# An LSTM with residual: moving eleven loads of x behind the first seeds

## The edit

Of x's blocks 4 to 15, only block 4 stays behind Wh in SyncE's queue, with a semaphore of its own. Blocks 5 to 15 are issued behind the seeds of chunk 4, which is the fifth. VectorE waits for block 4 where it waited for all twelve, and for the other eleven ahead of the loop over blocks from 1.

```diff
+        s_x_next = sem("x_first_block_of_loops")
         s_x_rest = sem("x_rest")
...
-            for blk in range(SCALED, XRING):
-                load_x(blk, s_x_rest)
+            load_x(SCALED, s_x_next)
...
             for chunk in range(QUADS, FIRST + QUADS):
                 place_seeds(chunk, chunk % QUADS, chunk // QUADS * ST, s_seed_in)
+                if chunk == QUADS:
+                    for blk in range(SCALED + 1, XRING):
+                        load_x(blk, s_x_rest)
...
             evacuate(QUADS, 0, 0, PROJ_BANKS[0], unit_now[:, 0:1])
-            dve.wait_ge(s_x_rest, X_LOADED)
+            dve.wait_ge(s_x_next, 16)
...
             for first, end, parts in BLOCK_SEGMENTS:
+                if first == 1:
+                    dve.wait_ge(s_x_rest, X_LOADED - 16)
                 with dve.Fori(first, end) as blk:
```

## What the kernel has to compute

```python
xW = jnp.einsum('ntd,dg->ntg', x, Wx) + b          # (8, 512, 2048)
def step(carry, xw_t):
    prev_h, prev_c = carry
    a = xw_t + prev_h @ Wh
    i = jax.nn.sigmoid(a[:, :Hd])
    f = jax.nn.sigmoid(a[:, Hd:2 * Hd])
    o = jax.nn.sigmoid(a[:, 2 * Hd:3 * Hd])
    g = jnp.tanh(a[:, 3 * Hd:])
    next_c = f * prev_c + i * g
    next_h = o * jnp.tanh(next_c)
    return ((next_h, next_c), next_h)
...
x = x + hs
```

## Where the time went without the edit

| what | us |
|---|---|
| time, median of three runs | 1960.82 (1958.73 to 1961.88) |
| profiled execution's own time | 1964.48 |
| its span in the profile | 1962.7 |
| TensorE matmuls busy | 1439.0 (73%) |
| VectorE busy | 1404.1 (72%) |
| ScalarE busy | 946.7 (48%) |

### Profiler output for the unedited kernel

One profiled execution on the slowest core, in us unless ns is written; L12 is line 12 of the kernel. 1 busy time (PEld: TensorE's weight loads), 2 busy tenths in 40 slices (PEclk: granted clock), 3 DMA queues, 4 the chain that ended last, 5 costly groups with the idle time before them and its releaser, 6 DMA issues.

```text
span 1962.7 us, 156978 instructions
## 1 busy us (share of the span) xinstructions
PE 1439.0 (73%) x67598; PEld 1096.9 (56%) x67598; DVE 1404.1 (72%) x7858; ACT 946.7 (48%) x3846; POOL 1.2 (0%) x9
## 2 busy tenths in 40 slices
PE   3577777777777777777777777777777777777764
PEld 1455555555555555555555555555555555555554
DVE  7567777777777777777777777777777777776665
ACT  3344444444544544445445444444444444444444
POOL 0000000000000000000000000000000000000000
PEclk9799999999999999999999999999999999999999
DMA  7211111111111211111111111111111111111110
GB/s 262 80 35 44 40 46 43 52 45 43 43 43 43 53 43 43 43 43 44 52 43 46 40 37 42 44 37 44 37 37 46 40 37 47 36 35 49 39 28 11
DMA packets 79681, 93.78 MB, mean 48 GB/s; under 512 B 4760, under 2 KB 70296, under 8 KB 78496
## 3 DMA queue, kind: packets, MB, share of 16 engines
q1 hardware_dynamic: 79648, 93.36, 17.5%
HBM read 17.84 MB, written 8.39 MB: 13 GB/s over the span
## 4 chain that ended last, share of the span: by engine, by line
PE 52%; DVE 33%; ACT 7%; issue 6%; DMA 1%; SPq 1%; DVEq 0%; ACTq 0%
PE rec L348 52%; DVE products L766 9%; DVE turned L751 8%; ACT gates L523 7%; DVE summed L758 4%; DVE h_win L789 4%; DVE h_win L781 2%; DVE gates L774 2%; DVE h_now L782 2%; SPq L270 1%; DVE most_parts L647 1%; DVE wx_lo L591 0%; DMA x_rows<-in_x_dram 0%; DMA seeds<-staged 0%; DVE x_most L647 0%
## 5 line engine op out<-in xcount | busy, mean ns | idle before, releaser
L348 PE MATMUL rec<-wh_parts,h_win 128*32 128x128 f16 x65536 | 1013.3, 220 | 476.1 <-DVE h_win L789 467.4
L348 PEld LDWEIGHTS rec<-wh_parts,h_win 128*32 128x32 f16 x65536 | 937.6, 97 | 653.0 <-issue 649.0
L523 ACT ACTIVATE gates<-summed 128x64 f32<-128x64 f32 x1024 | 262.4, 256 | 512.1 <-DVE summed L758 512.1
L751 DVE STREAM_TRANSPOSE turned<-rec 128x128 f32<-128x128 f32 x1024 | 324.6, 317 | 162.6 <-PE rec L348 113.4
L537 ACT ACTIVATE b_raw_then_rows<-h_win 128x64 f16 (+1 forms) x512 | 249.0, 486 | 319.8 <-DVE h_win L789 319.5
L766 DVE SCALAR_TENSOR_TENSOR products<-gates 128x48 f32<-128x48 f32 x1024 | 208.7, 204 | 121.0 <-ACT gates L523 121.0
L481 ACT ACTIVATE rec<-seeds 128x128 f32 (+1 forms) x1026 | 273.0, 266 | 7.3 <-DVE seeds L742 7.3
L529 ACT ACTIVATE tanh_c<-gates 128x16 f32<-128x16 f32 x1024 | 212.1, 207 | 131.6 <-DVE gates L774 131.6
L758 DVE TENSOR_TENSOR summed<-turned 128x64 f32<-128x64 f32 x1024 | 228.6, 223 | 17.4
L781 DVE TENSOR_TENSOR h_win<-products,tanh_c 128x16 f16<-128x16 f32 x1024 | 180.1, 176 | 78.6 <-ACT tanh_c L529 73.8
L335 PE MATMUL p_proj<-wx_hi,xt_hi 128*128 (+1 forms) x500 | 195.8, 392 | 5.2 <-DVE wx_lo L591 5.2
(11 more groups left out here) (108 smaller groups left out, 355.3 us busy)
## 6 DMA issues: line engine op xcount, KB each, us to landing
seeds<-staged SPq DMA_DIRECT2D x512, 128.0 KB
x_rows<-in_x_dram SPq DMA_DIRECT2D x32, 256.0 KB
out_dram<-b_raw_then_rows SPq DMA_DIRECT2D x32, 256.0 KB
seeds<-in_L_cond_Wx_dram SPq DMA_DIRECT2D x4, 1024.0 KB, 14.0
seeds<-in_L_cond_Wh_dram SPq DMA_DIRECT2D x4, 1024.0 KB, 23.3
b_raw_then_rows<-in_L_cond_b_dram SPq DMA_DIRECT2D x1, 1024.0 KB, 18.3
h_rows<-in_cond_dram SPq DMA_DIRECT2D x1, 16.0 KB
```

Source lines behind the costliest of these rows:

```text
L348: m = nc.tensor.matmul(to[j * ROWS:(j + 1) * ROWS, :].rearrange("p (g f) -> p g f", g=GATES), window(win, k, q), by_gate(w)[:, k, :, q * C ...
L523: nc.scalar.activation(gates[cut][:, 0:GATES * GC], summed[cut][:, :], ACT.Tanh, scale=unit_reg).then_inc(s_gates[cut], 1)
L751: nc.vector.transpose(turned[u % 2][:, cut * GATES:(cut + 1) * GATES, :], rec[cut][:, 0:HALF].rearrange("p (g f) -> p g f", g=GATES)).then ...
```

## A guess before measuring

Where the change acts, the prediction took the first seeds, not the recurrence, to bound the kernel. 1960.8 us less 2.1 for earlier seeds plus 0.8 for slower code fetches gave 1959.5 us, range 1956.5 to 1963.0.

## On the chip

The kernel needs nearly the same time, 0.32% more.

The changed kernel takes 1966.01 us (median of seven runs, 1964.86 to 1967.76); the kernel before takes 1960.01 us beside it (seven runs, 1958.73 to 1961.88). The ratio is 1.0032, with a 95% interval of 1.0021 to 1.0044: slower by 6.0 us. The profiled execution after is one of the seven (1965.62 us, span 1963.8 us). That of before, 1964.48 us, lies above all seven of its kernel, and this turned out to matter.

What follows compares the result with a forecast made beforehand.

Steps and rivals of the forecast that it cites:

- The gain ends there: about 2.1 us: At VectorE's add of h0's product: it stops waiting for seeds and waits for TensorE's product instead, 68.4 - 66.3 us.
- The estimate beside it: First sixteen seed transfers: 2.1 MB at 160 GB/s take 13 us, landing by 62 to 64 us, ahead of h0's product.
- Some tenths of a us: TensorE's first code fetches in the first steps: each gap may grow this much behind x's packets, 0.8 us in all.
- The clock: First step's 3.63 us at half clock: may shorten a little if TensorE idles less; nothing was counted for it.
- The other side: Code fetches wait behind x: three gaps grow about 2.5 us each, 1966.2 us; slower by over 0.2% had chance 0.10.
- The blocks crossed from about 70 to 89 us, as forecast: First steps: the eleven blocks cross from about 71 to 90 us; the recurrence waits for none until block 1.

## Looking back

### Why the prediction was wrong

**The cause.** The change loses 6.0 us because the eleven blocks of x, 2.9 MB, now cross in the first steps, while TensorE fetches the code of its loop for the first time; two fetches come late, by 3.4 and 2.6 us, and TensorE's clock falls once more than without the traffic. With x moved past the first fetches and kept off the next seeds, all else as in the change, the kernel took 1959.65 us against 1960.46 (ratio 0.9995, 0.9986 to 1.0004). With the order of before and the same blocks loaded once more at that place it took 1969.59 us against 1961.83.

**"The gain ends there: about 2.1 us": this step failed.** It took the add of h0's product to wait for the first seeds behind x, and the change to take that wait away. It read the wait from the one trace of the kernel before, where that add waited 3.35 us for a seed transfer. In a second execution of the same kernel the add waited 1.21 us for TensorE's product and for no seed; the first step started at 67.26 us, and after the change at 67.50 us. The first trace was an execution in which x's blocks crossed at 160 GB/s instead of 203 GB/s, and its time of 1964.48 us lay outside the kernel's own range (1958.73 to 1961.88), which stood in the table beside it. The wait is only part of that excess: its first step started 2.63 us later than in the second execution, its fifth step was done 1.57 us later, and its span was 3.4 us longer; 1.1 us of the rest lie in the nineteenth and twentieth steps (4.25 and 4.14 us, 3.65 each in the second execution). In the second execution, and in one of the kernel that had the same order and loaded the eleven blocks again, there was nothing to gain; how often an execution waits as the first did, no run here tells. With the loss taken away the move measured 0.9995 (0.9986 to 1.0004): no gain is shown, and one of up to 2.7 us lies within the interval.

The estimate beside it was off too, without harm. The seeds alone were to take 13 us at 160 GB/s and land by 62 to 64 us. After the change, with no x in front, they moved at 128 GB/s from 50 to 65 us and were through at about 65.2 us, only 0.8 us before TensorE's product ended at 65.96; in the second trace of before, behind all of x, they were through at about the same time.

**"Some tenths of a us" for each code fetch, 0.8 us in all: this term was mis-sized.** The prediction named the gaps and the traffic rightly and sized them wrongly: the gaps grew by 3.3 to 4.5 us together, by which of four traces without the traffic they are compared with. Against the second trace of before, over the first four steps:

| | after | before, second trace | difference |
|---|---|---|---|
| start of the first step | 67.50 | 67.26 | 0.24 |
| three gaps | 5.24 + 2.62 + 0.14 = 8.00 | 1.48 + 1.72 + 1.52 = 4.72 | 3.28 |
| matmuls of steps 3 and 4 | 3.46 + 3.18 = 6.64 | 1.89 + 1.80 = 3.69 | 2.95 |

The sum is 6.47 us; the fourth step's products are turned at 93.75 us against 87.21, 6.54 us later. At the end 4.5 us are left between these two executions (spans of 1963.8 and 1959.3 us), mostly because in the second trace of before the fifth step's matmuls took 3.62 us where 2.0 is usual. Such a slow step belongs to the start of this kernel: each of the four traces in which no x crosses the first five steps (two of the kernel before, and the two changed kernels with x moved further back) has one among its third to fifth steps, of 3.02 to 3.62 us. From the start of the first step until the fifth step's products are turned these four take 23.5 to 25.2 us, 24.2 on average, and the changed kernel 29.9 us. Of the 5.7 us more, 4.0 us are gaps (8.00 us against 3.49 to 4.72) and 1.6 us the matmuls of the second to fifth steps (10.62 us against 8.89 to 9.28). The medians differ by 6.0 us.

What holds the fetch up can be seen on the queues. The view of the transfers gives the instruction queue (q8: packets, MB, share of 16 engines) its own line. Before, in its second trace, the code packet of the second step came between 73 and 74 us, some 1 us after that step's matmuls began at 72.54, and only one other packet moved with it:

```profile
q8 instruction: 1, 0.02, 5.9%
q14 instruction: 1, 0.01, 1.9%
```

After the change it came between 77 and 78 us, over 4 us after the step began at 72.78, amid x's packets (q1):

```profile
q1 hardware_dynamic: 73, 0.14, 44.8%
q8 instruction: 1, 0.02, 7.5%
```

The packet takes little longer to move (7.5% of 16 us is 1.2 us, against 0.9); it starts late, at 77.23 us where 73.56 was the time before. In both traces the matmuls go on some 1.5 us after it has moved, from which it is read that these packets are TensorE's code. The second late packet started at 85.48 us, 3.53 us after its step began (0.92 us before); the third, at 90.96 us with x past, was on time again, 0.96 us after its step began (1.06 us before). The Trainium skill says in "Runtime: NRT & Kernel Launch", section "Instruction fetch mechanics", that an engine's code comes in blocks of 16 KiB over a queue of its own, fetched while the block before is executed, and that the cost is mostly hidden. The 18 instruction packets of 0.29 MB that the profile's page counts on q8 agree with the size; here the cost is not hidden in the first turn of the loop, where the gaps are 1.5 to 1.7 us on quiet queues and up to 5.24 us beside x's packets. Why the packet starts late, at its descriptor or behind x's packets on its engine, no run here tells apart.

**The clock was left out.** The prediction counted the gaps alone and put nothing for TensorE's clock behind them. Windows of the changed kernel (stretch in us, length, busy time and count of TensorE's matmuls, its weight loads, VectorE, ScalarE and GpSimd, then the granted clock, DMA share and GB/s):

```profile
74.00:78.00 4.00, 0.75 (x55) 0.57 (x42) 0.54 (x2) 0.42 (x2) 0.00 (x0) 1.00 0.53 155
78.00:82.00 4.00, 1.73 (x8) 0.46 (x12) 1.29 (x10) 0.74 (x4) 0.00 (x0) 0.66 0.52 192
82.00:86.00 4.00, 3.42 (x121) 3.17 (x122) 0.94 (x5) 0.90 (x3) 0.00 (x0) 0.50 0.53 204
```

By the end of the gap of 5.24 us the granted clock has fallen to 0.50, which is 1.2 GHz of 2.4, and the same 121 matmuls take 3.46 us instead of 1.89. In the second trace of before it was 1.00 from 74 to 86 us, and it fell to 0.50 in the fifth step. So a late fetch was paid for twice; but as the traces without traffic have one slow step too, the clock's share of the loss is about 1.6 us and not the 2.95 us of the table.

**The other side was told, with its place.** The sentence that three gaps might grow by 2.5 us each, for 1966.2 us, named the mechanism and came within 0.2 us of the median; its parts were a gain of 2.1 us, of which nothing showed, and a cost of 7.5 us that was about 6: two late fetches and a slow step, not three late fetches. That it met the median so closely is luck. The chance of 0.10 for it came from the size of the fetch term, which no row showed under traffic.

**What was right.** The blocks crossed from about 70 to 89 us, as forecast (about 71 to 90), and the recurrence waited for none of them.

**A second place that the move can hit.** With all eleven blocks behind the sixth chunk's seeds, the seventh chunk's landed 12.39 us after their issue, and two steps lost 3.1 us: 1964.50 us against 1961.83 (ratio 1.0012, 1.0003 to 1.0022). With five blocks there and six behind the seventh chunk's seeds that loss was gone (1959.65 us against 1960.46).

### What to carry to other kernels

Ahead of the first turn of a long loop, ask what else the transfer queues carry in that turn: code fetches that left gaps of 1.5 to 1.7 us on quiet queues left 5.24 and 2.62 us beside a bulk load, and a slower clock for one step more. Loads that nothing waits for soon go behind that turn, and in pieces that fit between the transfers that something does wait for; here that gave back the loss and gained nothing more that the runs show. And before a wait of a few us in one trace is counted as a gain, compare that execution's time with the range of the runs: one that lies outside it may show waits that the others do not have.

### What the hardware showed that was not expected

- The same loads of x, in the same order, moved at 160 GB/s in one execution and at 203 GB/s in another, with 52.1% and 52.6% of the transfer engines' time. Within the changed kernel's own crossing the rate rose from 155 to 204 GB/s. What sets it is open.
- TensorE's clock falls in the first steps without any added traffic: in the second trace of before, the fifth step's matmuls took 3.62 us, and the next 1.99; in its first trace it was the third step's, at 3.29 us.
